# A one-core Perceiver layer: who halves the second batch's keys and the output weights, and when their sums are taken

**Profile.** The page is one execution under the profiler, slowest core; times in us unless marked ns, Lnnn a source line. Parts: engine busy times, 40 slices in busy tenths (PEclk is TensorE's granted clock), DMA queues, the critical chain, the costliest instruction groups (busy, mean ns, idle before and its releaser), DMA issues.

```text
span 1057.4 us, 24278 instructions
## 1 busy us (share of the span) xinstructions
PE 1006.1 (95%) x9456; PEld 703.2 (67%) x9456; DVE 896.5 (85%) x1307; ACT 724.7 (69%) x1140; POOL 387.9 (37%) x540
## 2 busy tenths in 40 slices
PE   6989988999999999999999999999999999999988
PEld 4444443666777767667677777777777775869877
DVE  5998788999999999999999999999999953655633
ACT  2234436887888888888888988889888872427632
POOL 3982251443554557657652323222323101100000
PEclk9999999999999999999999999999999999999989
DMA  7663352799999999999999999999999998050000
GB/s 250 212 211 101 101 133 54 170 203 204 214 211 212 215 204 200 188 202 193 191 209 217 212 204 208 203 205 219 193 219 202 208 223 316 1 201 20 2 21 20
DMA packets 587474, 184.32 MB, mean 174 GB/s; under 512 B 569056, under 2 KB 575200, under 8 KB 586720
## 3 DMA queue, kind: packets, MB, share of 16 engines
q1 hardware_dynamic: 587088, 182.25, 80.7%
q10 hardware_dynamic: 272, 0.52, 0.1%
HBM read 39.07 MB, written 1.05 MB: 38 GB/s over the span
## 4 chain that ended last, share of the span: by engine, by line
PE 54%; DVE 16%; DMA 6%; issue 4%; ACT 2%; POOL 0%; DVEq 0%; ACTq 0%; SPq 0%
DVE p_both L1017 9%; PE ps_o L1367 7%; PE ps_o L1368 7%; PE ps_o L1371 7%; DMA pt_both<-p_both 6%; DVE sized L1028 6%; PE ps_s L1348 4%; PE ps_s L1350 4%; PE ps_s L1349 4%; PE ps_t L1350 2%; PE ps_t L1349 2%; PE ps_t L1348 2%; PE ps_s L1523 1%; PE ps_s L1525 1%; PE ps_t L1536 1%
## 5 line engine op out<-in xcount | busy, mean ns | idle before, releaser
L1017 DVE SCALAR_TENSOR_TENSOR p_both<-prob,p_both 128x1024 f16<-128x1024 f32 x256 | 346.8, 1355 | 25.3 <-ACT p_both L708 24.8
L708 ACT ACTIVATE p_both<-prob 128x1024 f16<-128x1024 f32 x256 | 270.6, 1057 | 91.3 <-DMA pt_both<-p_both 74.6
L718 ACT ACTIVATE prob<-sized,nrow 128x1024 f32<-128x1024 f32 x256 | 291.2, 1138 | 14.2 <-DVE p_both L1017 12.5
L1367 PE MATMUL ps_o<-kn,pt_both 128*128 128x128 f16 x2048 | 256.4, 219 | 16.8 <-DMA pt_both<-p_both 16.5
L1368 PE MATMUL ps_o<-kn,pt_both 128*128 128x128 f16 x2048 | 256.1, 219 | 0.0
L1367 PEld LDWEIGHTS ps_o<-kn,pt_both 128*128 128x128 f16 x2048 | 199.7, 98 | 59.2 <-DMA pt_both<-p_both 19.9
L1028 DVE TENSOR_SCALAR_CACHE_REDUCE sized<-ps_s,against 128x1024 f32<-128x1024 f32 x170 | 216.7, 1274 | 2.0 <-PE ps_s L1350 1.8
L1368 PEld LDWEIGHTS ps_o<-kn,pt_both 128*128 128x128 f16 x2048 | 200.3, 98 | 25.2
L557 POOL TENSOR_TENSOR pair_sum<-rsum 128x2 f32<-128x2 f32 x64 | 37.9, 592 | 363.2 <-ACT prob L718 363.2
L1371 PE MATMUL ps_o<-kn,pt_both 128*128 128x128 f16 x2048 | 156.1, 219 | 0.0
L1348 PE MATMUL ps_s<-kt,q_hi 128*128 128x512 f16 x340 | 128.9, 379 | 1.4 <-DVE qcos L928 1.3
(11 more groups left out here) (213 smaller groups left out, 1706.1 us busy)
## 6 DMA issues: line engine op xcount, KB each, us to landing
wgu_raw<-w_gu_dram SPq DMA_DIRECT2D x11, 512.0 KB, 7.7
wq_s<-wq_t_dram SPq DMA_DIRECT2D x16, 256.0 KB, 5.2
wot_s<-wo_t_dram SPq DMA_DIRECT2D x16, 256.0 KB, 2.9
kvr<-ctx_kv_dram SPq DMA_DIRECT2D x8, 512.0 KB, 5.9
pt_both<-p_both SPq DMA_TRANSPOSE x256, 3.9
kvr<-w_mix_dram SPq DMA_DIRECT2D x4, 1024.0 KB, 7.7
wkcq_s<-w_kcq_dram SPq DMA_DIRECT2D x16, 192.0 KB, 3.7
wdn_raw<-w_dn_dram SPq DMA_DIRECT2D x1, 2816.0 KB, 14.0
```

The costliest lines, as they stand in the source:

```text
L708: nc.scalar.mul(p_hi(n), prob[:, n % 2, :], PSCALE).then_inc(hi_done, 1)
L718: nc.scalar.activation(prob[:, n % 2, :], sized[:, n % KEPT, :], ACT.Exp, bias=nrow[:, i, :], scale=-1.0, accum_out=rsum[:, i, c:c + 1]).t ...
L1017: nc.vector.scalar_tensor_tensor(out=p_lo(n), in0=prob[:, n % 2, :], scalar=PSCALE, in1=p_hi(n), op0=ALU.mult, op1=ALU.subtract).then_inc( ...
L1367: nc.tensor.matmul(o, pt_hi[:, k, :], kn[:, b, p, 0, keys], start=(n % NCH + k == 0), stop=False)
```

**Timings so far.**

- median of three runs: 1056.42 us (1054.99 to 1058.92)
- the profiled execution: 1059.17 us, span 1057.4 us
- busy over the span: TensorE 1006.1 us (95%), VectorE 896.5 (85%), ScalarE 724.7 (69%), GpSimd 387.9 (37%)
- granted TensorE clock, mean: 0.994 of full speed
- chain that ended last: TensorE 54%, VectorE 16%, DMA 6%

**Computes.**

```python
B, S, L = 2, 256, 4096; H, K, D_C, D_CQ, R = 16, 128, 128, 384, 64
hidden_q = layernorm(x)                                 # [2, 256, 512]
q_hk  = (hidden_q @ Wq.T).reshape(B, S, H, K)
q_big = rope(einsum('bshk,hkq->bshq', q_hk, w_kc_q))    # 384 wide
kv_r  = rope(ctx_512)                                   # [2, 4096, 128]
q_r = einsum('bshq,hqr->bhsr', q_big, W_qr)
k_r = einsum('bld,hdr->bhlr', kv_r, W_kr)
attn = softmax(einsum('bhsr,bhlr->bhsl', q_r, k_r), axis=-1)
ctx_c = einsum('bhsl,bld->bhsd', attn, kv_r)
ctx = einsum('bhsd,hkd->bhsk', ctx_c, w_kc_kv)
x = x + ctx.transpose(0, 2, 1, 3).reshape(B, S, H * K) @ Wo.T
```

**Modification.** The second batch's eight key pieces and the sixteen heads' output weights are now split one piece every eight chunks, from chunk 7 on: ScalarE scales and, a chunk later, rounds to the high half; VectorE subtracts for the low half another chunk later. GpSimd keeps the first batch's keys and the queries. Of the sums of the output weights, four pairs stand before the attention and four at chunks 6, 8, 10 and 12; the last two pairs of query sums are at chunks 2 and 4. The bound from them is taken at chunk 14 instead of 5, and the powers are formed at chunk 18 instead of 7. TensorE's fourth scores stand ahead of `q_rotated` of the last pair, two further scores ahead of `q_absorbed`.

```diff
+SPLIT_FROM, SPLIT_EVERY = 7, 8
+EARLY_SIZES = 4
+SPLITS = NP + H
...
+        def split_place(k):
+            if k < NP:
+                return kvr[:, 1, k * PIECE:(k + 1) * PIECE], kn[:, 1, k, 0, :], kn[:, 1, k, 1, :], kscale
+            h = k - NP
+            return wo_abs[:, h * D:(h + 1) * D], wo16[:, h, 0, :], wo16[:, h, 1, :], wscale
...
 # GpSimd
             for t in range(NQT):
-                if t == NCH:
+                if t == 3 * NCH:
                     pool.wait_ge(power_ok, 4 + 6 + 8)
                     pool.wait_ge(qabs_ok, H)
...
-                if t % 2 and t // 2 < NP:
-                    split_keys(1, t // 2)
-                if 2 * NP <= t < 2 * NP + H:
-                    split_weights(t - 2 * NP)
...
 # ScalarE, while the queries are formed
                 take_d(2 * p + 3)
                 take_qabs(p)
-                if p:
-                    size_weights(p - 1)
-            size_queries(H // 2 - 2)
-            take_qr(H // 2 - 1)
-            size_weights(H // 2 - 2)
-            take_qabs(H // 2 - 1)
+            for p in range(EARLY_SIZES):
+                size_weights(p)
...
+            def scale_up(k):
...
+                src, _, _, scale = split_place(k)
+                nc.scalar.mul(kn_raw[:, :], src, scale).then_inc(split_raw, 1)
+            def high_half(k):
+                act.wait_ge(split_raw, k + 1)
+                nc.scalar.copy(split_place(k)[1], kn_raw[:, :]).then_inc(split_half, 1)
...
 # ScalarE, in the attention, per chunk n
                 exponents(n)
                 take_hi(n)
-                if n == 2:
-                    size_queries(H // 2 - 1)
-                    size_weights(H // 2 - 1)
-                if n == 5:
+                if n == 0:
+                    take_qr(H // 2 - 1)
+                if n == 1:
+                    take_qabs(H // 2 - 1)
+                if n in (2, 4):
+                    size_queries(H // 2 - 3 + n // 2)
+                if 6 <= n < 6 + 2 * (H // 2 - EARLY_SIZES) and n % 2 == 0:
+                    size_weights(EARLY_SIZES + (n - 6) // 2)
+                if n == 3 * NCH + 2:
                     take_bound(2, 1 + SOON, WO_COL)
+                k = (n - SPLIT_FROM) // SPLIT_EVERY
+                if 0 <= k < SPLITS and (n - SPLIT_FROM) % SPLIT_EVERY == 0:
+                    scale_up(k)
+                if 0 <= k < SPLITS and (n - SPLIT_FROM) % SPLIT_EVERY == 1:
+                    high_half(k)
...
 # VectorE, in the attention, per chunk n
+            def low_half(k):
+                dve.wait_ge(split_half, k + 1)
+                _, hi, lo, _ = split_place(k)
+                nc.vector.tensor_tensor(lo, kn_raw[:, :], hi, ALU.subtract)\
+                  .then_inc(kn_done if k < NP else wo_done, 1)
...
                 take_lo(n)
-                if n == 7:
+                k = (n - SPLIT_FROM) // SPLIT_EVERY
+                if 0 <= k < SPLITS and (n - SPLIT_FROM) % SPLIT_EVERY == 2:
+                    low_half(k)
+                if n == 4 * NCH + 2:
                     largest_weights()
                     back_to_scores(2, 1 + SOON, 1 + H, WO_COL + 1, 4 + 6 + 1)
...
 # TensorE
             scores(2)
+            scores(3)
             q_rotated(H // 2 - 1)
-            scores(3)
+            scores(4)
+            scores(5)
             q_absorbed(H // 2 - 1)
-            for n in range(4, AHEAD):
+            for n in range(6, AHEAD):
                 scores(n)
...
             for n in range(NCHUNK):
+                if n == 3 * NCH:
+                    pe.wait_ge(ctx_done, 2)
+                    pe.wait_ge(qsum_ok, H)
+                    pe.wait_ge(wsum_ok, H)
+                    add_up(ps_o[:, 1, 0:WO_COL - 1 - SOON], qsum[:, SOON:2 * H])
                 if n + AHEAD < NCHUNK:
                     scores(n + AHEAD)
-                if n == NCH:
+                if n == 3 * NCH:
                     pe.wait_ge(bound_ok, 3)
                 weighed_keys(n)
-                if n == 1:
-                    pe.wait_ge(qsum_ok, H)
-                    pe.wait_ge(wsum_ok, H)
-                    add_up(ps_o[:, 1, 0:WO_COL - 1 - SOON], qsum[:, SOON:2 * H])
```

More of the change, by code:

```diff
@@ L172, in build @@
                 whole = sb(st, "whole", [P, 40])
+                prob = sb(st, "prob", [P, 2, CHUNK])
                 sized = sb(st, "sized", [P, KEPT, CHUNK])
                 p_both = sb(st, "p_both", [P, RING, 2, CHUNK], F16)
+                c_both = sb(st, "c_both", [P, 2, TPH, 2, P], F16)
                 pt_both = sb(st, "pt_both", [P, TURNED, 2, CHUNK // P, P], F16)
-                c_both = sb(st, "c_both", [P, 2, TPH, 2, P], F16)
-                beyond = sb(st, "beyond", [P, 384])
-                prob = sb(st, "prob", [P, 2, CHUNK])
+                a_size = sb(st, "a_size", [P, B * S], BF16)
         xres = sb(stack, "xres", [P, NT, D])
@@ L259, in build @@
         ctx_in = [sem(f"ctx_in{i}") for i in range(2)]
-        wo_sized = sem("wo_sized")
-        wo_half = sem("wo_half")
+        split_raw = sem("split_raw")
+        split_half = sem("split_half")
         wo_done = sem("wo_done")
@@ L525, in _, with split_keys @@
                 kv_rope(2 * pair + 1, 1, pair + 1)
-            def split_keys(b, p):
+            def split_keys(p):
                 cols = slice(p * PIECE, (p + 1) * PIECE)
-                nc.gpsimd.tensor_tensor(kn_raw[:, :], kvr[:, b, cols], kscale.to_broadcast([P, PIECE]),
+                nc.gpsimd.tensor_tensor(kn_raw[:, :], kvr[:, 0, cols], kscale.to_broadcast([P, PIECE]),
                                         ALU.mult).then_inc(knh_done, 1)
                 pool.drain()
-                nc.gpsimd.tensor_copy(kn[:, b, p, 0, :], kn_raw[:, :]).then_inc(knh_done, 1)
+                nc.gpsimd.tensor_copy(kn[:, 0, p, 0, :], kn_raw[:, :]).then_inc(knh_done, 1)
                 pool.drain()
-                nc.gpsimd.tensor_tensor(kn[:, b, p, 1, :], kn_raw[:, :], kn[:, b, p, 0, :],
+                nc.gpsimd.tensor_tensor(kn[:, 0, p, 1, :], kn_raw[:, :], kn[:, 0, p, 0, :],
                                         ALU.subtract).then_inc(kn_done, 1)
@@ L564, in row_sum @@
                 nc.gpsimd.tensor_tensor(lrec[:, i, :], lsum[:, i, :], minus[:, :], ALU.pow).then_inc(lrec_ok, 1)
[L566 to L575, removed]
             pool.wait_ge(power_ok, 4)
@@ L579, in _ @@
             for p in range(NP):
-                split_keys(0, p)
+                split_keys(p)
             pool.wait_ge(power_ok, 4 + 6)
@@ L641, in size_queries @@
                 act.wait_ge(qabs_ok, 2 * p + 2)
-                if p:
-                    act.wait_ge(wsum_ok, 2 * p)
+                if p == H // 2 - 2:
+                    act.wait_ge(wsum_ok, 2 * EARLY_SIZES)
                 for h in (2 * p, 2 * p + 1):
@@ L647, in size_queries @@
                     src = qctx.rearrange("p (b c) -> p b c", b=B)[:, :, h * S:(h + 1) * S]
-                    nc.scalar.activation(q_size[:, :].rearrange("p (b s) -> p b s", b=B), src, ACT.Abs,
+                    junk = q_size if p < H // 2 - 2 else a_size
+                    nc.scalar.activation(junk[:, :].rearrange("p (b s) -> p b s", b=B), src, ACT.Abs,
                                          accum_out=qsum[:, h:h + 1]).then_inc(qsum_ok, 1)
@@ L653, in size_weights @@
                 act.wait_ge(d_ok, 2 * p + 2)
-                act.wait_ge(qsum_ok, 2 * p + 2)
+                act.wait_ge(qsum_ok, H - 4 if p < EARLY_SIZES else H)
                 for h in (2 * p, 2 * p + 1):
@@ L657, in size_weights @@
                         act.wait_ge(wsum_ok, h)
-                    nc.scalar.activation(q_size[:, :], wo_abs[:, h * D:(h + 1) * D], ACT.Abs,
+                    junk = q_size if p < EARLY_SIZES else a_size
+                    nc.scalar.activation(junk[:, :], wo_abs[:, h * D:(h + 1) * D], ACT.Abs,
                                          accum_out=qsum[:, H + h:H + h + 1]).then_inc(wsum_ok, 1)
@@ L719, in exponents @@
                                      scale=-1.0, accum_out=rsum[:, i, c:c + 1]).then_inc(exp_done, 1)
+            def scale_up(k):
+                if k:
+                    act.wait_ge(kn_done, NP + min(k, NP))
+                    if k > NP:
+                        act.wait_ge(wo_done, k - NP)
+                else:
+                    act.wait_ge(kn_done, NP)
+                if k == NP:
+                    act.wait_ge(power_ok, 4 + 6 + 8)
+                src, _, _, scale = split_place(k)
[3 more added lines that the diff above has]
+                nc.scalar.copy(split_place(k)[1], kn_raw[:, :]).then_inc(split_half, 1)
             def take_context(t):
@@ L1420, in _ @@
             for n in range(NCHUNK):
-                if n + AHEAD < NCHUNK:
-                    scores(n + AHEAD)
-                if n == NCH:
-                    pe.wait_ge(bound_ok, 3)
-                weighed_keys(n)
-                if n == 1:
+                if n == 3 * NCH:
+                    pe.wait_ge(ctx_done, 2)
```

(5 more changed lines are left out.)

**Estimate beforehand.** The prediction took VectorE to bound the attention while GpSimd halves the output weights, and TensorE otherwise. Its sum was 1056.4 - 10 - 3 + 1, about 1044 us, between 1036 and 1054.

**Effect.** The kernel now needs 1.1% less time.

The changed kernel takes 1044.83 us, the median of four runs (1043.84 to 1049.99), against 1056.37 us before; the ratio is 0.9892, with a 95% interval from 0.9856 to 0.9927. It is faster by 11.5 us (a fifth execution took 1042.73 us). The profiled execution is the longest of the four: 1049.99 us, with a span of 1048.2 us, so positions in its trace come out some 5 us later at the end than in the median run.

A forecast was written before the change was run, and what follows sets the result against it.

The forecast's parts named there:

- 13 us gained because the splitting leaves GpSimd: In the attention, moving the splitting off GpSimd saves about 10 us over 72 output-weight chunks and perhaps 3 us before.
- 1 us lost at the start: Before and early in the attention, ScalarE's added work, partly hidden behind existing waits, costs 1 us net.
- The step that failed there: At the attention's start, the first exponential (175.68 us) can come about 3 us earlier, fourth scores no longer behind the queries.
- The second step that failed: In the attention, 24 VectorE subtractions of about 0.69 us, 0.09 us a chunk, barely fit roughly 0.14 us idle.
- The contention: GpSimd's large tiles slow VectorE's remainder (line 1017) in the attention: 1525 ns against 1262, 263 ns a chunk.
- TensorE's bound of 2.63 us a chunk: In the attention without GpSimd's halving, TensorE bounds at 2.63 us a chunk, so only 0.15 us can be cashed.
- The 3 us of the keys' stretch: The attention's stretch before the output weights are split, where the keys are split, gives perhaps 3 us more.
- The charge for ScalarE at the start: Among the first 15 chunks ScalarE takes on about 8 us more, from sums and three copies, some hidden behind waits.
- The strongest way to the other side: VectorE keeps the pace: subtractions (16.6 us) and the start's 8 us on the path, 19 us returned: about 1062 us.

**Why the forecast time was right and its reason was not.**

The forecast was 1044 us and 1044.83 was measured. It was added up from two terms: 13 us gained because the splitting leaves GpSimd (10 while the output weights are split, 3 while the keys are), and 1 us lost at the start. Both were wrong, in opposite directions. That their sum came out is luck.

**The main cause of the gain is the start, not the splitting.** With only the sums, the copies and the scores moved, and the keys and weights still split on GpSimd, the kernel took 1045.86 us against 1056.26: 10.4 of the 11.5 us. With the six pairs of sums put back between the queries it took 1052.92 us, 8 us more than the changed kernel (by the ratios to the kernel before, 0.9968 against 0.9892). The forecast had charged the start 1 us net. The granted clock can be some of it, but not all: at a mean of 0.997 or 0.998 over the span eight runs of the kernel before average 1054.9 us and the four of the kernel with the splitting left on GpSimd 1045.5, and the three runs of the kernel before at 1.00 still took 1050.8 to 1053.7.

**The step that failed there** was to read the start from the end of the queries' stage on, and to give nothing for the sums that leave that stage. The forecast said that the first exponential can come "about 3 us earlier", because the fourth scores no longer stand behind the queries. Those 3 us are there: from the last copy of the stage (`qhk`) to the first exponential it took 20.93 us before and 17.56 after, and 20.40 with the old order of the scores put back. But the first exponential came 12.6 us earlier in the trace, since the stage itself ended 9.2 us earlier. The stage in which the queries are formed is a ring: ScalarE rounds the next head's query weights, VectorE subtracts, TensorE multiplies, ScalarE copies. The two sums of a round (one pair of heads) stood in that ring, in front of the rounding. ScalarE's timeline of the kernel before shows them:

```profile
148.43 0.59 ACT L637 COPY arena<-ps_s 128x512 f32<-128x512 f32 x1
148.91 0.64 ACT L658 ACTIVATE q_size<-arena 128x512 bf16<-128x512 f32 x1
149.44 0.20 ACT L658 ACTIVATION_READ_ACCUMULATOR q_size<-arena 128x1 f32 x1
149.68 0.63 ACT L658 ACTIVATE q_size<-arena 128x512 bf16<-128x512 f32 x1
150.21 0.19 ACT L658 ACTIVATION_READ_ACCUMULATOR q_size<-arena 128x1 f32 x1
150.31 0.60 ACT L616 CAST wq_hi<-wq_s 128x512 fp32r<-128x512 f32 x1
```

and of the changed kernel the same place of the round:

```profile
140.25 0.59 ACT L632 COPY arena<-ps_s 128x512 f32<-128x512 f32 x1
140.72 0.63 ACT L611 CAST wq_hi<-wq_s 128x512 fp32r<-128x512 f32 x1
```

The rounding follows the copy by 0.47 us instead of 1.88. VectorE's subtraction at 150.94 us in the kernel before, from which the forecast took 0.69 us as the price of a subtraction, carried this in its last bracket: VectorE had sat idle for 1.93 us until that very rounding was done. Over the stage VectorE's wait for the roundings fell from 13.0 us before to 4.7 us. ScalarE was busy 48.5 of the 134 us from 26 to 160 us in the kernel before, and was on the path all the same.

Of the 9.2 us, 5 are the ring's in every trace: from the ninth of the sixteen roundings to the last it took 63.8 to 63.9 us in the three traces with the sums in the ring, and 58.7 to 59.2 in the five without. Another 4 arose in a single step, from the eighth rounding to the ninth: 13.3 us before, 9.6 after. There VectorE's subtraction took 2.86 us beside a large addition of GpSimd, TensorE waited 3.20 us for it, and TensorE's granted clock then fell to 0.50. With the sums put back the step took 12.3 us and the clock fell, too; the kernel with only the splitting moved has the code of before in this stage, but there the step took 8.6 us at full clock. So this second part is not in every execution; in how many of the timed ones it is, the record does not show. The last copy of the stage began at 154.75 us before, at 153.68 with the sums put back, at 148.85 with only the splitting moved, and at 143.4 to 145.5 in the five traces without the sums.

**The second step that failed** was that the 24 subtractions on VectorE fit, "barely", in its idle time. The splitting moved by itself took the kernel from 1056.26 to 1051.23 us, 5.0 us instead of 13. The contention was read rightly: the remainder went from 1525 to 1253 ns there, and stayed at 1530 ns in the kernel that kept the splitting on GpSimd. TensorE's bound of 2.63 us a chunk also held: in the changed kernel's chain of waits its last products for successive chunks begin at 452.07, 454.70 and 457.34 us, steps of 2.63 and 2.64 us. But the pace between the ends of tiles 17 and 32, where the output weights used to be split, became 161.44/60 = 2.69 us, a gain of 5.3 us where 10 were forecast; and from tile 32 to 49, where the kernel before ran at 178.66/68 = 2.63, it rose to 181.39/68 = 2.67. The 3 us of the keys' stretch, for which the forecast gave no reason, did not come: from the end of tile 4 to that of tile 17 it took 142.6 us before, 142.7 after and 142.4 with the splitting moved alone. Doing the subtractions twice showed what they cost: 10.8 us more for 24. If the first 24 cost as much as the second, the move gave back some 11 of about 16 us; that the first cost as much is argued from the second, not measured.

**The charge for ScalarE at the start** was about 8 us of added work, with room for it to hide. In the trace the lead fell by 4.2 us from the end of the first tile to that of the fourth (12.16 to 7.94 us). The sums are the smaller part of that: these three tiles took 33.4 us before, 37.6 after, but 34.8 both with the splitting left on GpSimd and with the splitting begun 16 chunks later, and both have the sums. The rest goes with the first pieces of the splitting and, in this one execution, with TensorE's lower clock from 204 to 208 us.

**The strongest way to the other side**, that VectorE keeps the pace and the subtractions lie on the path, had the mechanism right in part (two thirds of a doubled subtraction lie there) and its sum wrong: it held the start to be dearer, too.

**What stays open.** The moved sums and the moved splitting measure 10.4 and 5.0 us alone and 11.5 together. The intervals just allow that they add up, but the kernel with the splitting begun 16 chunks later, 9.4 us below the one before, speaks against it. Between the ends of tiles 4 and 64 the traces show 645.0 us before, 643.3 after, 640.3 with the splitting moved alone. The two other kernels with the splitting moved and a later start are as quick there (640.5 with the sums put back, 639.8 with the old order of the scores), and the one with the splitting begun later is not (644.0). Why the splitting gains less behind the earlier start was not found.

**What to carry to other kernels.**

Before pricing what a change does in the long stage, follow every instruction that it moves back to where it stood, and look what waited behind it: an engine that is idle for most of a stage can still hold it up, here by 1.4 us a round, when its work stands ahead of the one operation that the next engine waits for. The last bracket of a row is as much a part of it as its duration. And when two engines run at 95 and 100% of a stage, work added to the slower-looking one is not free: price it at most of its duration (here two thirds) until a kernel with the work doubled says otherwise. A time that comes out as forecast says nothing of its reasons; moving one part alone does.

**What the runs showed of the hardware.**

Two engines at one memory. In the kernel before, in the queries' stage, VectorE's subtraction began 0.03 us after a large addition of GpSimd (timeline, both engines):

```profile
73.84 2.86 DVE L896 TENSOR_TENSOR wq_lo<-wq_s,wq_hi 128x512 fp32r<-128x512 f32 x1 [0.47 <-ACT wq_hi L616]
...
73.81 2.34 POOL L520 TENSOR_TENSOR kvr<-kvr,krot 128x1024 f32 x1 [0.17 <-issue]
```

It took 2.86 us where the shortest of its group takes 0.68: it lasted nearly as if it had begun only when GpSimd's was done (2.34 + 0.68 = 3.02). The addition itself was not lengthened: the eight of its line took 2.34 to 2.63 us. The Trainium skill, in "SBUF — State Buffer", section "SBUF: two separate sides", says that the shared port pair is an exclusive lock, and that a VectorE instruction with two inputs in SBUF takes part in it against a GpSimd instruction that reads SBUF. The traces agree: the remainder, which has two such inputs, was at most 2117 ns before and 1477 ns after, against medians of 1217 and 1223; the maxima, which read PSUM, took 1273 to 1276 ns in both stretches of either kernel.

The clock. Behind that long subtraction TensorE waited 3.20 us, up to 76.75 us, and its granted clock fell from full speed to the lower of its two levels (0.50, 1.2 GHz). The windows of the kernel before (stretch, busy time of TensorE first, then the other engines, clock, DMA share, GB/s):

```profile
72.00:76.00 4.00, 1.55 (x4) 0.38 (x2) 3.53 (x3) 1.78 (x5) 3.83 (x2) 0.96 0.77 264
76.00:80.00 4.00, 3.25 (x8) 2.58 (x9) 3.96 (x7) 0.00 (x0) 1.89 (x3) 0.50 0.40 151
80.00:84.00 4.00, 4.00 (x12) 2.22 (x12) 3.94 (x6) 1.70 (x4) 3.67 (x3) 0.69 0.00 0
```

and the second of them in the kernel with only the splitting moved, which has the same code here and in which no matmul waited more than 1.1 us for that subtraction between 60 and 90 us:

```profile
76.00:80.00 4.00, 4.00 (x17) 1.21 (x16) 3.92 (x7) 2.40 (x6) 3.58 (x3) 1.00 0.35 101
```

The step from the eighth rounding to the ninth was 4.8 us shorter there. In the changed kernel's trace TensorE waited 2.16 us for a transposed tile, up to 204.65 us, and the windows behind it show a granted clock of 0.69 and then 0.50 before 0.96:

```profile
202.00:204.00 2.00, 0.48 (x3) 0.00 (x0) 2.00 (x3) 1.97 (x4) 0.84 (x3) 1.00 0.55 120
204.00:206.00 2.00, 1.35 (x14) 1.36 (x15) 1.70 (x4) 1.91 (x6) 0.00 (x0) 0.69 1.25 282
206.00:208.00 2.00, 2.00 (x16) 1.45 (x14) 1.19 (x2) 1.91 (x3) 0.00 (x0) 0.50 1.18 255
208.00:210.00 2.00, 2.00 (x25) 1.49 (x24) 1.97 (x5) 1.06 (x1) 0.00 (x0) 0.96 0.96 218
```

The kernel with the subtractions done twice was busy only 1.08 and 0.51 us in the windows from 200 to 204 us and kept 1.00 behind them: of two pauses of like size one was followed by the lower level and the other was not.

Also unexpected was how much the queries' stage varies between executions of the same code: its last `qhk` copy began at 154.75 us in the kernel before and at 148.85 in the kernel with only the splitting moved, and most of that is the step with the lower clock. So some 4 of the 9.2 us by which the stage was shorter in the trace after the change differ from one execution to the next; the timed runs, not the trace, carry the 10.4 us.
